# Seven extra matmuls in a vision-transformer block: three ahead of score 2 of pairs 2 and 3, one ahead of pair 1's transposes

### What is the reference?

```python
h = tokens(x, W, b, class_token, pos_embed)             # 197 x 192 an image
h = h + attn_a(layernorm(h), w_qkv, w_proj, b_proj)     # 1 + s + s*s/2, relu, then divided by its sum
# layer b, large half; small half: sum of gumbel_weights[i] * branch i
x = h + attn_branch(ln(h, g1, b1), w_qkv, w_proj, b_proj, heads)
#   a = softmax(einsum('bhnd,bhmd->bhnm', q, k) * scale); o = einsum('bhnm,bhmd->bhnd', a, v)
out = x + mlp_branch(ln(x, g2, b2), w1, b1, w2, b2)     # gelu(x @ w1 + b1) @ w2 + b2
```

### What does the change do?

A table gives the steps that get extra matmuls, and how many. A step is (pair, layer, kind, number): score 2 of pairs 2 and 3 of layer b gets three, and the first of the second pair of transposes of pair 1 gets one. They stand behind the wait for the step's PSUM bank and ahead of its other waits. Each multiplies a 128 x 128 block of the weights `w_in["b"]` with 396 columns of the same weights, in all 128 rows, and writes the bank that the step then overwrites, so that nobody reads the result. All else is the same.

```diff
+FILL = {(1, "b", "xT", 2): 1, (2, "b", "score", 2): 3, (3, "b", "score", 2): 3}
...
         def tensor_step(pe, step):
             ...
             if step in plan.earlier_users:
                 wait_bank(pe, step)
+            for _ in range(FILL.get(step, 0)):
+
+                nc.tensor.matmul(psum[:, t, 0:TP], w_in["b"][:, 0, 0:128], w_in["b"][:, 0, 0:TP], start=True, stop=True)
             if what == "tok":
```

### What does the profiler show before the change?

How to read it: one execution, slowest core, us unless ns; L and a number is a source line. 1 busy time by engine, 2 the same in 40 slices (tenths; PEclk the granted TensorE clock), 3 DMA queues, 4 the chain that set the end, 5 groups by cost and what they waited for, 6 DMA issues and landing times.

```text
span 269.0 us, 7313 instructions; the slowest of 8 cores (267.0 to 269.0 us)
## 1 busy us (share of the span) xinstructions
PE 253.6 (94%) x2778; PEld 205.9 (77%) x2778; DVE 208.2 (77%) x516; ACT 193.8 (72%) x335; POOL 66.1 (25%) x54
## 2 busy tenths in 40 slices
PE   8798999999999989799999998999998999999994
PEld 5698997897798768677777877687765685769994
DVE  6077986676796888599999799969769975897762
ACT  1015479878769868789898998867599899927520
POOL 9005150310733740004801219201020001204000
PEclk9979999999999999999999999679997999999999
DMA  6967586470376748118000181003700000000111
GB/s 134 272 212 265 146 221 159 113 172 2 57 217 180 205 118 212 45 44 224 10 3 5 41 202 37 1 2 61 213 5 1 25 27 0 2 0 2 45 49 45
DMA packets 11920, 25.41 MB, mean 94 GB/s; under 512 B 3175, under 2 KB 6510, under 8 KB 11886
## 3 DMA queue, kind: packets, MB, share of 16 engines
q1 hardware_dynamic: 11022, 24.33, 33.9%
q10 hardware_dynamic: 864, 0.61, 1.2%
HBM read 9.02 MB, written 1.22 MB: 38 GB/s over the span
## 4 chain that ended last, share of the span: by engine, by line
PE 51%; DVE 17%; ACT 11%; issue 7%; SPq 7%; DMA 5%; POOL 1%; ACTq 0%; DVEq 0%; POOLq 0%
PE psum L722 28%; SPq L861 6%; PE psum L894 5%; PE psum L926 4%; ACT probs L1141 4%; DMA img<-in_x 3%; DVE neg_max L1349 3%; PE psum L879 3%; PE psum L937 2%; PE psum L958 2%; DVE qk_lo L1342 2%; ACT xn L1106 2%; PE psum L749 2%; PE psum L1022 1%; ACT qk_hi L1120 1%
## 5 line engine op out<-in xcount | busy, mean ns | idle before, releaser
L1141 ACT ACTIVATE probs<-psum 99x792 f32<-99x792 f32 x96 | 73.7, 834 | 12.5 <-PE psum L722 12.1
L1349 DVE TENSOR_REDUCE neg_max<-psum 99x4 f32<-99x788 f32 x48 | 44.9, 972 | 6.7 <-PE psum L722 6.4
L1194 POOL TENSOR_TENSOR rstd_b<-ve_b,neg_half 99x8 f32<-99x8 f32 (+1 forms) x8 | 10.9, 1356 | 119.4 <-DVE ve_b L1300 119.4
L1166 ACT ACTIVATE hid<-psum,bias_fc 128x396 f32<-128x396 f32 x48 | 26.6, 592 | 15.4 <-PE psum L722 14.2
L722 PE MATMUL psum<-probs,vt_b 99*32 99x198 f32 (+1 forms) x384 | 21.8, 365 | 0.0
L1342 DVE SCALAR_TENSOR_TENSOR qk_lo<-psum,q_scale,qk_hi 128x396 fp32r<-128x396 f32 x24 | 14.3, 627 | 7.3 <-ACT qk_hi L1120 7.2
L722 PE MATMUL psum<-q_st_b,k_st_b 64*99 64x198 f32 x192 | 17.0, 281 | 3.1 <-DMA q_st_b<-max_rows 1.7
L722 PE MATMUL psum<-probs,vt_a 99*32 99x198 f32 (+1 forms) x384 | 19.9, 335 | 0.0
L722 PEld LDWEIGHTS psum<-q_st_b,k_st_b 64*99 64x99 f32 x192 | 11.5, 165 | 9.9 <-issue 6.5
L722 PE MATMUL psum<-k_st_b,q_st_b 63*99 63x198 f32 x192 | 17.5, 279 | 1.5 <-DMA k_st_b<-qk_hi 0.9
L937 PE MATMUL psum<-w_tok,img 128*99 128x192 f32 x72 | 15.4, 375 | 1.9 <-DMA img<-in_x 1.9
(11 more groups left out here) (146 smaller groups left out, 593.1 us busy)
## 6 DMA issues: line engine op xcount, KB each, us to landing
img<-in_x SPq DMA_DIRECT2D x14, 297.0 KB, 4.7
q_st_a<-qk_hi SPq DMA_DIRECT2D x16, 148.5 KB, 2.9
k_st_a<-qk_hi SPq DMA_DIRECT2D x16, 148.5 KB, 3.0
q_st_b<-qk_hi SPq DMA_DIRECT2D x16, 148.5 KB, 2.9
k_st_b<-qk_hi SPq DMA_DIRECT2D x16, 148.5 KB, 3.1
q_st_a<-qk_lo SPq DMA_DIRECT2D x8, 148.5 KB, 3.1
k_st_a<-qk_lo SPq DMA_DIRECT2D x8, 148.5 KB, 2.9
q_st_b<-qk_lo SPq DMA_DIRECT2D x8, 148.5 KB, 3.1
```

Of the source, the lines that this page charges most:

```text
L1141: nc.scalar.activation(probs[0:T, 2 * (w % GROUPS) + n % 2, :, :], psum[0:T, t:t + 2, 0:TP], func, bias=bias)\
L1166: ins = nc.scalar.activation(hid[:, k, :], psum[:, t, 0:TP], ACT.Gelu, bias=bias_fc1[:, n % 6:n % 6 + 1])
L1194: nc.gpsimd.tensor_tensor(rstd[k][:, first:2, :], ve[k][:, first:2, :], neg_half[:, 4 * first:8].rearrange("p (a b) -> p a b", b=4), ALU.p ...
L1349: nc.vector.tensor_reduce(dst, src, AX.X, ALU.max, negate=True).then_inc(sem[f"bank_read{t}"], 1)
```

### How long did it take before?

| what | value |
|---|---|
| time, median of 2 runs | 273.03 us (272.74 and 273.33) |
| time of the profiled execution | 270.83 us |
| its span on the slowest core | 269.0 us |
| TensorE (PE) busy | 253.6 us, 94% |
| VectorE (DVE) busy | 208.2 us, 77% |
| ScalarE (ACT) busy | 193.8 us, 72% |
| share of PE in the chain that ended last | 51% |

### Faster or slower?

Run time went down by 0.73%.

The median went from 272.9 us (35 runs) to 270.98 us (36 runs); the ratio of after to before is 0.9927, with a 95% interval of 0.9905 to 0.9949. By the ratio that is 2.0 us less (1.9 us by the medians), within 2% and clear of the noise.

What follows compares the result with a forecast made beforehand. ScalarE and VectorE, nearly full, were taken to limit the thin stretches at first, and half-clock TensorE the work behind. Savings of 1.4 and 0.5 us less a 0.5 us price gave 271.6 us, between 270.0 and 273.7 us.

Steps and rivals of the forecast that it cites:

- The thin stretch makes the clock fall, and extra work keeps it up: TensorE, not the limit at 168-171 and 202-205 us, loses clock to 0.50 behind both; extra matmuls there prevent it.
- The first fall costs 1.4 us: Clock fall from 171 us: removing it saves 1.4 us, from core 0, without it, ending 1.4 us ahead of core 7.
- The second fall costs 0.5 us and goes too: Clock fall behind 202 to 205 us: removing it saves an estimated 0.5 us; core 6, without it, ends with core 7.
- the way in which I said it could go wrong: Clock falls all the same or later on some core; most of 1.4 us added, nothing back, 274.4 us.
- The price that gets through is 0.5 us: Seven matmuls of 0.195 us, 1.4 us in all, ahead of work ScalarE isn't ready for; 0.5 us gets through.
- The sum: Whole kernel: -1.4 - 0.5 + 0.5 = -1.4 us, or 271.6 us.

### Why was the prediction right, with one fall priced too low and the other not removed?

The main cause: TensorE's granted clock no longer falls to half speed after about 168 us (on core 7 it was 0.50 from 171 to 174 us before, and 1.00 after). Without full-row matmuls at that place it fell there on 17 of 24 cores profiled (the kernel before twice, and the kernel with only the last three), with them on 0 of 24 (all seven, the first four alone, and fourteen). With the first four alone the kernel already took 0.9934 of the time before; all seven took 0.9927.

In what follows the first place is that of the first four extra matmuls (ahead of score 2 of pair 2 and of pair 1's transposes), and the second that of the last three (ahead of score 2 of pair 3). The first stage runs from ScalarE's table load ahead of pair 2's exponentials, at about 166 us, to the one ahead of pair 3's, at about 200 us; the second from there to the end. A core is called undisturbed in a stage in which its clock did not fall.

The prediction was 271.6 us, 1.4 us less; the measured median is 270.98 us, 2.0 us less. It had five steps.

*The thin stretch makes the clock fall, and extra work keeps it up.* The second half of this held at the first place. That it is the work and not the delay is shown by two kernels with matmuls at the same seven places. Seven of a quarter of the rows, which last just as long (0.80 us for three, against 0.81), let the clock fall on 5 of 8 cores, and the kernel took 1.0075 of the time before. Tiny ones of 2 moving columns let it fall on 8 of 8 cores, and the ratio was 1.000. That the stretch ahead makes the clock fall because TensorE has little to do in it is not shown by itself: core 7 kept its clock with 2.22 us busy from 168 to 171 us after the change, and lost it with 2.42 before. What brings the clock back is not shown either: on core 7 before it was 0.50 from 174 to 177 us, 0.70 from 177 to 178 and 1.00 from 178 to 181, with TensorE busy without a pause from 170.5 us on, and from 181 to 200 us it was at 1.00 on all eight cores. Nor is there a long idle wait ahead of the fall: on core 7 before, TensorE was busy for 2.42 of the 3.00 us ahead of it, with no idle piece over 0.46 us in it. The two places on core 7 before (start, us; in brackets the idle time ahead):

```profile
168.21 0.43 PE L722 MATMUL psum<-q_st_b,k_st_b 64*99 64x198 f32 x4 [0.46 <-DVE neg_max L1349]
170.16 0.56 PE L954 MATMUL psum<-ident,xn 99*128 99x99 f32 x4 [0.29 <-ACT probs L1141]
```

The extra matmuls do not fill this idle time: on core 7 after they start behind it, with 0.46 us idle ahead of the three and 0.35 us ahead of the single one.

*The first fall costs 1.4 us.* This was too small. I took it from the ends of two cores, 0 without and 7 with that fall, 1.4 us apart. But core 0 took 2.4 us less for the first stage and 1.5 us more for the second, in which its own fall was the longer (with 0.55 us from what came ahead of both stages, that makes the 1.4), so that the second fall hid a part of the first. Taken inside the stage, an undisturbed core needs 31.99 us for the first stage, one with the fall 33.85 to 35.88, and the mean of the 24 cores without extra matmuls there is 34.09 us. So the fall costs 2.1 us on average, the seven cores counted in that did not have it.

*The second fall costs 0.5 us and goes too.* This step failed twice. The fall is worth more: an undisturbed core needs 67.5 us for the second stage, and the mean of the 24 cores without extra matmuls there (before twice, and the first four alone) is 68.5 us, so it costs 1.0 us on average, and up to 2.3 us on one core. And it did not go: with three matmuls there the clock still fell on 9 of 16 cores, against 17 of 24 without them. The stage's mean went from 68.5 to 68.2 us; with the first four alone it was 68.3, so what the last three bring is not clear of the noise. With six the clock fell on 2 of 8, but the kernel of fourteen took 0.9948 of the time before and not less than 0.9927. So the way in which I said it could go wrong, the clock falling all the same, did come true at this place: the slowest core of after is slow by such a fall (70.1 us for its second stage, against 67.6 undisturbed). That the gain at this place, 0.3 us net of a price of 0.1 us, came near my 0.5 us is luck: the fall is worth twice that, and it went only in part.

*The price that gets through is 0.5 us.* This was about right, though the work behind it was not. I took 0.195 us for each matmul, 1.4 us in all, from two in a chain of before; in the chain of core 7 after, three take 0.82 us and the single one 0.45 us. An undisturbed first stage grew from 31.99 to 32.38 us, so four matmuls cost 0.4 us. An undisturbed second stage grew from 67.5 to 67.6 us, so three cost 0.1 us. The rest of the queue time is hidden. ScalarE, busy for 2.95 of the 3.00 us from 168 to 171 us, had exponentials in hand, which I take for the reason. The extra matmuls are on the chain of waits of core 7 after, though (start, us, what):

```profile
166.53 1.85 DVE neg_max L1353 x2
168.38 0.04 issue
168.43 0.82 PE psum L920 x3
169.24 0.38 PE psum L723 x4
169.62 0.02 issue
169.64 0.84 ACT probs L1145
170.49 0.04 issue
170.53 0.45 PE psum L920
170.98 0.34 PE psum L958 x4
```

Against this price stand the transposes and the products of `probs` and `vt_b` behind them, which before the change ran at half clock for the most part (0.50 from 171 to 174 us, 0.55 from 174 to 178). The chain of waits of core 7 of before, and in the second fence of after:

```profile
172.24 1.32 PE psum L958 x8
173.56 5.66 PE psum L722 x59
```

```profile
172.27 0.77 PE psum L962 x8
173.04 4.27 PE psum L723 x62
```

The eight transposes start at the same time in both, 172.24 and 172.27 us: by then the clock, kept, has made up for what the extra matmuls held up. They are done in 0.77 us in place of 1.32. Behind them 62 matmuls take 4.27 us where 59 took 5.66.

The kernel with twice as many shows that this price does not stay low. Six in a row take 1.35 us against 0.81 for three, and two take 0.62 against 0.45, so that the matmuls added take 0.7 us more at the first place and 0.5 us more at the second. The first stage grew by another 0.7 us, and the undisturbed second stage by 0.5. So the matmuls beyond the first seven counted nearly in full.

*The sum.* Predicted: -1.4 - 0.5 + 0.5 = -1.4 us. Measured by stage: -2.1 + 0.4 in the first and -0.3 with its price in the second, -2.0 us. The sign was right, and so was the mechanism at the first place. The forecast is 0.6 us short, and that is the 0.7 us by which the first fall was priced too low.

What stays open: why the clock is held at the first place and not, with three matmuls, at the second, why it falls on some cores and not on others, and whether the last three are worth having (0.9927 with them, 0.9934 without, within the intervals of both). The runs do not show what the chip counts.

### What carries over to other kernels?

Where the clock row of the page (PEclk) falls in the middle of a kernel, look at the stretch ahead of it, core by core: four matmuls over all rows, put where the engine that waits for TensorE still had work in hand, held it here (0 falls on 16 cores, against 17 on 24 without) and returned 1.7 us net of their price. Price such a fall between two marks inside its stage, on cores with and without it; the ends of cores mix it with all that comes before and after. Try the places one by one and count falls on all cores, as one place may carry the whole gain and another only its price; too many matmuls eat the gain (0.9948 with fourteen, 0.9927 with seven), and partly filled ones can cost time with nothing in return (1.0075 with a quarter of the rows).

### What did the hardware show that was not expected?

- With the same instructions in the same order, some cores keep the clock and some lose it: before, cores 0 and 3 had no first fall and cores 1 and 6 no second one, and in another execution of the same kernel they were cores 0 and 5, and 1 and 3. So a fall has to be counted over many cores, and the kernel's time is that of the unluckiest.
- Busy time of TensorE does not tell it: core 7 kept its clock with 2.22 us busy from 168 to 171 us (after) and lost it with 2.42 (before).
- The rows fed mattered at equal duration: three 128 x 128 by 396 matmuls and three 32 x 128 by 396 ones both took 0.8 us, and the first fall was on 0 of 8 cores with the former and on 5 of 8 with the latter.
- Rows alone did not do it either: 28 matmuls over all 128 rows, but of 32 weight columns and 2 moving ones, left the first fall on 8 of 8 cores.
